# Router logits in the prologue, constants first on GpSimd, masks and output additions on VectorE: attention with routed experts on eight cores

### What is the reference?

```python
def reference(x, Wq, Wk, Wv, sim_matrix, gates, q_proj, k_proj, v_proj, o_proj):
    xn = _layernorm(x)
    s = _attn(xn, Wq, Wk, Wv)
    g = _silu(_ffn(xn, sim_matrix, gates, q_proj, k_proj, v_proj, o_proj))
    return x + s * g

def _attn(c, Wq, Wk, Wv):            # 16 heads of 64
    Q, K, V = c @ Wq, c @ Wk, c @ Wv
    alpha = softmax(Q K^T / 8)       # over ALL keys
    return where(causal, alpha, 0) @ V

def _ffn(h, ...):                    # 8 experts, head width 128
    logits = unit(h) @ unit(sim_matrix) - sigmoid(gates)
    mask = logits > 0                # or the two largest, if none is positive
    routing_weights = softmax(where(mask > 0, relu(logits), -1e9))
    q, k, v = [einsum('tc,ecd,te->td', h, w, mask) for w in (q_proj, k_proj, v_proj)]
    a = softmax(where(causal, q k^T / sqrt(128), min)) @ v
    return einsum('td,edc,te->tc', a, o_proj, mask * routing_weights)
```

### Which lines change?

- The constants (`onb`, `idb`, a new triangle `tri`, the ones columns of the values) are made by GpSimd ahead of its three first weight loads; VectorE waits for them only after the statistics of the second group.
- The router logits are no longer fill "L" in `FB`: TensorE makes them in the prologue in `PVB`, 16 tiles after the fourth projection group, then four tiles after each later one.
- `route1` stands at 1.0 unit, `rexp` at 10 (nine units on; before, four), `route2` at 12.
- Fill of the first pair starts six units in, in another order.
- Masks and `add1` move from GpSimd to VectorE's list; a mask is now a product with `tri`.
- The second pair's K and Q weights wait for 22 and 23 prologue projections in place of 24.

```diff
     if p == 0:
         ffn = [Group("E", 0, b) for b in range(3)]
-        return ([Group("L", 0, 0)] + nx[:6] + [Group("T", 0, 0)] + nx[6:12] + ffn[:1] + nx[12:15] + ffn[1:2]
-                + nx[15:20] + ffn[2:] + nx[20:])
+        return (nx[:6] + [Group("T", 0, 0)] + nx[6:8] + nx[10:12] + ffn[:1] + nx[8:10] + nx[12:14] + ffn[1:2]
+                + nx[14:20] + ffn[2:] + nx[20:])
...
-                self.pace(pair_groups(p), [], s0, s1, 0.96, wt)
+                self.pace(pair_groups(p), [], s0 + (6 if p == 0 else 0), s1, 0.96, wt)
...
-                pool.append((u + 2.1, "mask", u))
+                dve.append((u + 2.1, "mask", u))
...
-        tl = self.g_end[Group("L", 0, 0)] + 2.0
+        tl = 1.0
         act.append((tl - 20, "invr", 0))
         dve.append((tl, "route1", 0))
-        act.append((tl + 4.0, "rexp", 0))
-        dve.append((tl + 6.0, "route2", 0))
+        act.append((tl + 9.0, "rexp", 0))
+        dve.append((tl + 11.0, "route2", 0))
...
+            dve.append((max(self.first_of[(7, 0)] + 18 + 7.4 * k, kt + 24) + 0.7, "add1", k))
...
-            pool.append((ts + 0.3, "add1", k))
-            sp.append((ts + 3.0, "store", k))
+            sp.append((ta + 0.3, "store", k))
...
-        CLASS = {"evac": 0, "pve": 0, "xm": 1, "aw": 1, "gate": 1, "red": 2}
+        CLASS = {"evac": 0, "pve": 0, "xm": 1, "aw": 1, "gate": 1, "mask": 1, "red": 2}
... (gpsimd_prog)
-        self.load_w(e, "wk", 0, 1).then_inc(sem["dWk"], 16)
-        self.load_w(e, "wq", 0, 0).then_inc(sem["dWq"], 16)
-        self.load_w(e, "wv", 0, 2).then_inc(sem["dWv"], 16)
         e.memset(s.onb[:], 1.0)
         e.drain()
         e.affine_select(s.idb[:], s.onb[:], [[1, 128]], ALU.is_equal, 0.0, base=0, channel_multiplier=-1)
+        e.affine_select(s.tri[:], s.onb[:], [[1, 128]], ALU.is_ge, 0.0, base=0, channel_multiplier=-1)
...
         e.drain().then_inc(sem["g_init"], 1)
+        self.load_w(e, "wk", 0, 1).then_inc(sem["dWk"], 16)
+        self.load_w(e, "wq", 0, 0).then_inc(sem["dWq"], 16)
+        self.load_w(e, "wv", 0, 2).then_inc(sem["dWv"], 16)
... (tensor_prologue, after each projection group n)
+                if n == 3:
+                    e.wait_ge(sem["v_snn"], 1)
+                    self.tensor_router(e, range(16))
+                elif n > 3:
+                    self.tensor_router(e, range(4 * n, 4 * n + 4))
+
+    def tensor_router(self, e, tiles):
+        s, sem = self, self.sem
+        for t in tiles:
+            for ct in range(8):
+                mm = e.matmul(s.PVB[:, t * 8:t * 8 + 8],
+                              s.xnT[:, ct * 4096 + t * 128:ct * 4096 + t * 128 + 128],
+                              s.snn[:, ct * 8:ct * 8 + 8],
+                              start=(t == 0 and ct == 0), stop=(t == 31 and ct == 7), skip_group_check=True)
+            if t == 31:
+                mm.then_inc(sem["p_lg"], 1)
... (vector_prog)
+            elif kind == "add1":
+                e.drain()
+                e.wait_ge(sem[f"dXl{y % 4}"], 16 * (y // 4 + 1))
+                e.tensor_tensor(s.xs[y % 4][:, 0:896], s.xs[y % 4][:, 0:896], s.ssl[y % 4],
+                                ALU.add).then_inc(sem["v_add1"], 1)
... (vector_prologue)
-        e.wait_ge(sem["g_init"], 1)
-        e.tensor_copy(s.idf[:], s.idb[:])
...
             if g == 1:
+                e.wait_ge(sem["g_init"], 1)
+                e.tensor_copy(s.idf[:], s.idb[:])
...
+        e.wait_ge(sem["p_lg"], 1)
+        e.tensor_copy(s.lg[:], s.PVB[:, 0:256]).then_inc(sem["v_lg"], 1)
...
+    def vector_mask(self, e, u):
+        s, sem = self, self.sem
+        x = PLAN.units[u]
+        no = PLAN.mask_no[u]
+        e.wait_ge(sem["a_ex"], u + 1)
+        if no >= 2:
+            prev = [v for v, n in PLAN.mask_no.items() if n == no - 2][0]
+            e.wait_ge(sem["p_pv"], PLAN.pv_no[prev] + 1)
+        mt = s.MT[:, (no % 2) * 512:(no % 2) * 512 + 512]
+        base = (u % NEB) * 1024
+        if x.kind in "DG":
+            e.tensor_tensor(mt.rearrange("p (h t q) -> p h t q", h=2, t=2),
+                            bass.AP(s.EB, base, [[NEB * 1024, 128], [512, 2], [256, 2], [1, 128]]),
+                            bass.AP(s.tri, 0, [[128, 128], [0, 2], [0, 2], [1, 128]]), ALU.mult
+                            ).then_inc(sem["v_mk"], 1)
```

More of the change, by code:

```diff
@@ L111 @@
 Z_PER = (4, 4, 3, 3, 3, 3, 2, 0)
-QUANTA = {"Q": 8, "K": 8, "V": 8, "L": 64, "T": 2, "E": 64, "Y": 8, "A": 1, "Z": 8}
+QUANTA = {"Q": 8, "K": 8, "V": 8, "T": 2, "E": 64, "Y": 8, "A": 1, "Z": 8}
 class Plan:
@@ L265, in order_engines @@
                 assert self.g_start[g] > self.end_of[(g.p - 1, m_free)], g
-        tl = self.g_end[Group("L", 0, 0)] + 2.0
+        tl = 1.0
         act.append((tl - 20, "invr", 0))
         dve.append((tl, "route1", 0))
-        act.append((tl + 4.0, "rexp", 0))
-        dve.append((tl + 6.0, "route2", 0))
-        assert self.g_start[Group("T", 0, 0)] > tl + 8
+        act.append((tl + 9.0, "rexp", 0))
+        dve.append((tl + 11.0, "route2", 0))
+        assert self.g_start[Group("T", 0, 0)] > tl + 13
         sp.append((self.g_end[Group("T", 0, 0)] + 3, "mtst", 0))
@@ L329, in order_engines @@
             ts = when[("sg", k)]
-            sp.append((ts - 9.2 if k < 4 else max(ts - 9.2, when[("sg", k - 4)] + 3.5), "xload", k))
+            ta = when[("add1", k)]
+            sp.append((ts - 9.2 if k < 4 else max(ts - 9.2, when[("add1", k - 4)] + 3.0), "xload", k))
             sp.append((ts - 9.1, "sload", k))
             sp.append((ts - 9.0, "gload", k))
-            pool.append((ts + 0.3, "add1", k))
-            sp.append((ts + 3.0, "store", k))
+            sp.append((ta + 0.3, "store", k))
         for m in range(8):
@@ L348, in ticks @@
         if kind == "evac":
-            return {"E": 1.0, "L": 0.5}.get(y.kind, 0.78)
-        return {"pve": 0.5, "fin": 2.3 if kind == "fin" and y[0] < 7 else 1.4, "xm": 1.35, "aw": 1.35, "gate": 1.35, "sg": 0.75, "sgl": 1.1,
+            return {"E": 1.0}.get(y.kind, 0.78)
+        return {"pve": 0.5, "fin": 2.3 if kind == "fin" and y[0] < 7 else 1.4, "xm": 1.35, "aw": 1.35, "gate": 1.35, "sg": 0.75, "add1": 1.1, "sgl": 1.1, "mask": 0.5,
                 "route1": 5.0, "route2": 2.5}[kind]
     def line_up(self, items):
-        CLASS = {"evac": 0, "pve": 0, "xm": 1, "aw": 1, "gate": 1, "red": 2}
+        CLASS = {"evac": 0, "pve": 0, "xm": 1, "aw": 1, "gate": 1, "mask": 1, "red": 2}
         PATIENCE = {1: 1.5, 2: 1.8, 3: 5.0}
@@ L368, in line_up @@
             want[("sgl", m)] = [("fin", (7, m))]
+        for t in range(32):
+            want[("add1", t)] = [("sg", t)]
         for k in range(32):
@@ L453, in alloc @@
         s.onb = sb("onb", 128, BF16)
+        s.tri = sb("tri", 128, BF16)
         s.bn6 = sb("bn6", 48)
@@ L489, in alloc @@
             + ["g_init", "v_init", "v_ve", "a_rs", "v_nb", "a_xn", "p_tr", "v_ev", "p_q0", "a_q0",
-               "v_sq", "p_n2", "v_n2", "a_n2", "v_snn", "a_lna", "v_dd", "a_invr", "v_r1", "a_rx",
-               "a_gx", "p_qk", "a_ex", "p_pv", "v_rd", "g_mk", "v_pve", "v_fin", "p_fg", "v_fe",
-               "v_xm", "p_xm", "v_aw", "a_th", "v_g", "v_sg", "v_sgl", "g_add1", "v_o7", "g_y"]
+               "v_sq", "p_n2", "v_n2", "a_n2", "v_snn", "a_lna", "v_dd", "p_lg", "v_lg", "a_invr", "v_r1", "a_rx",
+               "a_gx", "p_qk", "a_ex", "p_pv", "v_rd", "v_mk", "v_pve", "v_fin", "p_fg", "v_fe",
+               "v_xm", "p_xm", "v_aw", "a_th", "v_g", "v_sg", "v_sgl", "v_add1", "v_o7", "g_y"]
         )
@@ L621, in sync_prog @@
                 if y >= 4:
-                    e.wait_ge(sem["g_add1"], y - 3)
+                    e.wait_ge(sem["v_add1"], y - 3)
                 else:
@@ L646, in sync_prog @@
                 tile = super_tiles(y // 4)[y % 4]
-                e.wait_ge(sem["g_add1"], y + 1)
+                e.wait_ge(sem["v_add1"], y + 1)
                 e.dma_start(outr[:, tile, 0:896], s.xs[y % 4][:, 0:896]).then_inc(sem[f"dO{y % 4}"], 16)
@@ L693, in gpsimd_prog @@
         e.drain().then_inc(sem["g_init"], 1)
+        self.load_w(e, "wk", 0, 1).then_inc(sem["dWk"], 16)
+        self.load_w(e, "wq", 0, 0).then_inc(sem["dWq"], 16)
+        self.load_w(e, "wv", 0, 2).then_inc(sem["dWv"], 16)
         for kind, y in PLAN.pool:
[L695 to L716, removed]
+            if kind == "wk":
                 if y == 1:
-                    e.wait_ge(sem["p_q0"], 24)
+                    e.wait_ge(sem["p_q0"], 22)
                 else:
@@ L729, in gpsimd_prog @@
                 if y == 1:
-                    e.wait_ge(sem["p_q0"], 24)
+                    e.wait_ge(sem["p_q0"], 23)
                 else:
@@ L759, in gpsimd_prog @@
                 e.dma_start(s.EW[:, y * 1024:y * 1024 + 1024], d["op"][y, :, :]).then_inc(sem["dEo"], 16)
[L760 to L764, removed]
         e.drain()
@@ L786, in tensor_prog @@
                     e.wait_ge(sem["v_pve"], PLAN.block_no[key])
+                elif first:
```

(18 more changed lines are left out.)

### Where does the old version spend its time?

One profiled execution on the slowest core, in us unless ns is written; L12 is line 12 of the kernel. 1 busy time (PEld: TensorE's weight loads), 2 busy tenths in 40 slices (PEclk: granted clock), 3 DMA queues, 4 the chain that ended last, 5 costly groups with the idle time before them and its releaser, 6 DMA issues.

```text
span 2222.9 us, 67946 instructions; the slowest of 8 cores (2210.2 to 2222.9 us)
## 1 busy us (share of the span) xinstructions
PE 1946.0 (88%) x24214; PEld 1159.6 (52%) x24214; DVE 1402.9 (63%) x5022; ACT 2057.2 (93%) x2288; POOL 300.0 (13%) x337
## 2 busy tenths in 40 slices
PE   2879999999899998999899998997778788898886
PEld 2545664566556665566545554455544444454454
DVE  4647766777677776777667776773444467755542
ACT  3679999999999999999999999998999999998998
POOL 0030000000000000000122222221000000022322
PEclk9969999999999999999999999999999999999997
DMA  7491011100011011101500000012000011288985
GB/s 181 138 94 25 14 21 21 21 16 18 16 21 21 16 21 18 21 17 21 49 4 12 7 11 9 7 16 37 12 9 4 26 51 63 66 252 227 257 252 181
DMA packets 131239, 126.24 MB, mean 57 GB/s; under 512 B 90720, under 2 KB 107360, under 8 KB 130912
## 3 DMA queue, kind: packets, MB, share of 16 engines
q1 hardware_dynamic: 79840, 107.21, 16.8%
q0 software_dynamic: 51072, 14.68, 6.8%
HBM read 103.85 MB, written 32.70 MB: 61 GB/s over the span
## 4 chain that ended last, share of the span: by engine, by line
PE 60%; ACT 19%; issue 12%; DVE 5%; DMA 2%; ACTq 0%; DVEq 0%; SPq 0%; POOL 0%; POOLq 0%
PE RG L889 21%; ACT EB L1347 18%; PE PVB L940 11%; PE FB L973 7%; PE FB L1010 5%; PE FB L1020 4%; PE FB L980 4%; PE FB L1004 3%; PE FB L1006 3%; DVE EB L1164 2%; PE RG L868 1%; DMA WS<-g_sp 1%; PE RG L843 1%; DMA MB<-mT 1%; ACT XM L1323 1%
## 5 line engine op out<-in xcount | busy, mean ns | idle before, releaser
L1347 ACT ACTIVATE EB<-RG 128x1024 bf16<-128x1024 f32 (+2 forms) x2176 | 1975.0, 1035 | 95.4 <-PE RG L889 69.1
L1164 DVE SCALAR_TENSOR_TENSOR EB<-EB 128x256 bf16<-128x256 bf16 (+3 forms) x1904 | 735.9, 435 | 182.0 <-ACT EB L1347 180.2
L889 PE MATMUL RG<-QT,KTb 64*128 64x256 bf16 (+1 forms) x2688 | 240.0, 275 | 75.9 <-ACT EB L1347 67.2
L940 PEld LDWEIGHTS PVB<-VAb,EB 128*128 128x128 bf16 x5216 | 203.7, 98 | 126.9 <-issue 104.2
L889 PE MATMUL RG<-QT,KTa 64*128 64x256 bf16 (+1 forms) x2176 | 210.9, 274 | 61.4 <-ACT EB L1347 56.0
L706 POOL TENSOR_SCALAR_AFFINE_SELECT MT<-EB 128x512 bf16<-128x512 bf16 x128 | 102.2, 799 | 1163.1 <-ACT EB L1347 1106.4
L940 PE MATMUL PVB<-VAb,EB 128*128 128x65 bf16 (+1 forms) x5216 | 247.1, 188 | 12.7 <-issue 4.5
L973 PE MATMUL FB<-xnT,WS 128*128 128x512 bf16 x896 | 246.1, 385 | 4.1 <-DVE XM L1241 1.9
L940 PEld LDWEIGHTS PVB<-VAa,EB 128*128 128x128 bf16 x4224 | 178.2, 99 | 124.0 <-issue 101.7
L1004 PE MATMUL FB<-XM,EW 128*128 128x256 bf16 x1024 | 238.8, 272 | 0.0
L1006 PE MATMUL FB<-XM,EW 128*128 128x256 bf16 x1024 | 238.6, 272 | 0.0
(11 more groups left out here) (132 smaller groups left out, 1742.3 us busy)
## 6 DMA issues: line engine op xcount, KB each, us to landing
EW<-x SPq DMA_DIRECT2D x32, 512.0 KB, 6.6
XM<-wT SPq DMA_DIRECT2D x32, 512.0 KB, 6.2
MB<-mT SPq DMA_DIRECT2D x16, 512.0 KB, 4.2
g_sp<-EW SPq DMA_DIRECT2D x32, 256.0 KB, 4.4
s_sp<-S SPq DMA_DIRECT2D x112, 64.0 KB, 1.7
KTa<-x SPq DMA_DIRECT2D x16, 448.0 KB, 7.0
VAa<-s_sp SPq DMA_DIRECT2D x32, 224.0 KB, 7.3
WS<-g_sp SPq DMA_DIRECT2D x32, 224.0 KB, 7.4
```

The lines of the kernel that those rows point to most:

```text
L889: mm = e.matmul(bank[:, h * 512 + c0:h * 512 + c0 + w], sta[64 * h:64 * h + 64, s0:s0 + 128], mov[64 * h:64 * h + 64, m0:m0 + w], start=Tr ...
L940: mm = e.matmul(s.PVB[:, o:o + w], sta, V[:, v0:v0 + w], start=(first and y == 0), stop=(end and y + 1 == len(todo)), skip_group_check=True)
L1164: op = e.scalar_tensor_tensor(a, a, 1.0, b, ALU.mult, ALU.add, accum_out=s.PART[:, col:col + 1])
L1347: e.activation(s.unit_cols(u, s.eb(u)), s.unit_cols(u, s.RG[u % 3][:, :]), AF.Exp, scale=(SC_FFN if x.kind == "F" else SC_MAIN)).then_inc( ...
```

### How long did it take before?

| | |
|---|---|
| time, median of 3 (range) | 2222.8 us (2219.93 to 2231.31) |
| the profiled execution's own time | 2224.49 us |
| its span, slowest core (cores from 2210.2) | 2222.9 us |
| TensorE matmul busy | 1946.0 us (88%) |
| VectorE busy | 1402.9 us (63%) |
| ScalarE busy | 2057.2 us (93%) |
| GpSimd busy | 300.0 us (13%) |
| exponentials of the units, ScalarE | 1975.0 us in 2176 |
| reductions, VectorE | 735.9 us in 1904 |
| chain of waits | TensorE 60%, ScalarE 19%, issue 12%, VectorE 5%, DMA 2% |

### What was predicted before the run?

ScalarE's exponentials were taken to set the pace between start-up and the last pair. The sum 2222.8 - 9 - 4 - 1 + 3 gave about 2212; masks no longer queueing behind descriptor builds made it 2210 us, range 2198 to 2222.

### Faster or slower?

Change in run time: -1.0%.

| | before | after |
|---|---|---|
| median (range) | 2227.06 us (2219.93 to 2232.64) | 2202.22 us (2195.53 to 2208.97) |
| ratio, 95% interval | | 0.9898 [0.9863, 0.9933] |
| span of the profiled execution, slowest core | 2222.9 us | 2193.8 us |
| VectorE busy | 1402.9 us (63%) | 1447.2 us (66%) |
| GpSimd busy | 300.0 us | 130.3 us |

The change makes the kernel 1.0% faster: 2222.8 x (1 - 0.9898) is 22.7 us, where 12.8 were forecast (the sum alone gives 11.0). The time, 2202.22 us, lies inside the range of 2198 to 2222. In some executions of every kernel the cores of one die show a lower granted clock and take longer; all ratios and compared times here leave those out.

What follows compares the result with a forecast made beforehand.

Steps and rivals of the forecast that it cites:

- the sum alone: Whole kernel: 2222.8 - 9 - 4 - 1 + 3, about 2212 us, before the likeliest case was put at 2210.
- some 2 more for masks that no longer queue behind weight loads: Masks on GpSimd: no longer queueing behind descriptor builds makes the likeliest case a little better, 2210 us against about 2212.
- Start-up: Prologue: constants first and the wait moved start VectorE's statistics 18 us earlier, at about 8 us; net about 9 us saved.
- the bound worked out from 108 against 254 GB/s: Start-up input: 146 GB/s more over the 20 us stretch is 2.9 MB, or 11.5 us at 254 GB/s.
- Router matmuls in the prologue: Prologue on TensorE: 256 weight loads take 9 us, of which the last two groups' 64, 2 us, lie behind the last transposes.
- Units: Score units: 4 us kept of ScalarE's 6.3 us wait for the routing chain, plus 1 us from router matmuls leaving the fill.
- the 1 us for the router matmuls taken from the fill: Fill: removing 9 us of router matmuls is worth only 1 us, because ScalarE binds there.
- Nine units on: Router exponential: nine units on, the routing chain runs while ScalarE works; 4 us of the 6.3 us wait saved.
- Masks and additions on VectorE: VectorE: 128 masks, some 50 us, and 32 additions mostly fit its gaps; later evacuations and reductions cost 3 us.
- The way to a slower kernel: Every super-tile: additions wait in VectorE's order and masks delay evacuations, 0.5 us at each of 64; 2241 us, slower 0.06.

### Why was the prediction right in kind and too small?

**Main cause.** Two small edits carry most of the gain, and the larger of them is the order of GpSimd's first statements: in the kernel before, VectorE's first statistics waited until 26.3 us for an identity matrix that GpSimd made behind three weight loads. Making the constants ahead of the weight loads, alone, took the kernel to 0.9939 [0.9917, 0.996] of before (13.6 us) and brought the first exponential from 109.4 to 98.0 us; moving the router exponential five units later, alone, to 0.9969 [0.9952, 0.9987] (6.9 us); both together to 0.9919 [0.989, 0.9947] (18.0 us). The whole change reaches 0.9898 [0.9863, 0.9933] (22.7 us). The traces agree: after is 22.3 us ahead of before at the 272nd of 2176 units, the end of the first of eight head pairs, and 26.0 us at the last. Of the 22.3 us the two edits together give 18.0. Another 3.7 us come with the logits in the prologue, the routing chain at the very start and the new order of the fill, which were moved together.

The forecast was a gain of 9 us at the start and 5 in the units, less 3 for the masks and additions, 11 in all, and some 2 more for masks that no longer queue behind weight loads. Twice the sum came, and the time stayed inside the range because the range reached 12 us to either side.

**Start-up, forecast 9 us, measured 11.2.** The reading was that VectorE waited for a constant that GpSimd made only behind three weight loads, and that of the 18 us won at the start 11.5 survive since the input then binds, less 2 us for router matmuls. With the constants moved alone the statistics start at 7.99 us, and the first exponential comes 11.4 us earlier: the bound worked out from 108 against 254 GB/s held. That is the sum's best term. The 20.69 us were read as the building of three loads' descriptors. What the traces show is a `drain` behind the loads that ended when the last of them had landed (the section on the hardware has the rows); whether building descriptors or moving the data took that time they do not say. The sum did not depend on it.

**Router matmuls in the prologue, forecast to cost 2 us, cost 1 to 2.** The 2 us were for the matmuls that stand behind the last transposes. From the end of the last transposes to the first exponential it takes 12.0 us on each of the 32 cores traced without router matmuls there, and 12.8 on each of the 32 with them: 0.8 us. The first exponential comes at 98.0 and 97.1 us in the two kernels with early constants and no router matmuls, and at 98.2 to 100.0 in the four with both. Earlier in the prologue they fill time in which TensorE waited for scaled input tiles: from 60 to 80 us it is busy for 16.98 us without them and for 19.89 with them.

**Units, forecast 4 + 1 us, measured 11.0 (8.5 by the 50th unit, 2.5 more by the 272nd).** Here the sum was mis-sized most. The forecast kept 4 us of the 6.3 that ScalarE waited for the routing chain, and with the exponential moved alone that was right: the first 50 units took 53.6 us instead of 57.6, and ScalarE's wait in front of the router exponential fell from 6.30 to 1.71 us. With early constants besides, they took 51.8. The term that was far too small is the 1 us for the router matmuls taken from the fill: with logits, chain and fill order moved as well, the first 50 units took 47.9 to 49.5 us and the next 222 took 199.7 to 202.6 instead of 203.7, 5 to 6 us in all in the units, of which the later first exponential takes back 1 to 3. The matmuls were priced by their own time, and not by what happens in the stretch around them. Two things differ there, and no run parts them.

The first is the clock. The granted clock by 20 us stretches of the kernel before (PE, PEld, DVE, ACT, POOL busy; PEclk; DMA share; GB/s):

```profile
100.00:120.00 20.00, 17.67 (x239) 11.91 (x238) 3.17 (x24) 12.35 (x16) 8.67 (x11) 0.83 0.37 34
120.00:140.00 20.00, 15.02 (x272) 10.13 (x272) 7.79 (x40) 18.93 (x22) 5.07 (x6) 0.74 1.42 128
140.00:160.00 20.00, 13.58 (x165) 7.48 (x164) 11.80 (x46) 11.46 (x15) 4.75 (x6) 0.67 1.03 99
```

and of the kernel after:

```profile
100.00:120.00 20.00, 16.14 (x152) 7.78 (x156) 12.23 (x58) 16.02 (x20) 11.34 (x13) 0.77 1.56 144
120.00:140.00 20.00, 16.93 (x199) 8.76 (x201) 12.97 (x55) 19.57 (x23) 0.88 (x1) 1.00 0.98 91
140.00:160.00 20.00, 17.73 (x245) 11.27 (x243) 15.17 (x55) 19.96 (x23) 0.87 (x1) 1.00 0.28 52
```

With the logits in the fill TensorE ran part of this stage at the lower of its two clock levels (1.2 GHz) in all three stretches, with them in the prologue in one only. From 120 to 160 us ScalarE worked 18.93 + 11.46 = 30.4 us before and 19.57 + 19.96 = 39.5 after; 6.3 of the 9.1 us between them are the wait for the routing chain.

The second is a stop of TensorE inside the row of router matmuls in the fill, described under "Open".

**Nine units on: needed only at the old place.** The forecast credited the gap's end to the exponential's distance from the chain. With the chain at the very start, an exponential four units on costs nothing that can be measured (49.4 us against 49.1 for the first 50 units, ratio 0.9909 against 0.9898). What matters there is that the chain starts at once: before, the logits were copied at 146.39 us but the chain began at 153.81, behind six reductions, the end of a block of outputs and an evacuation for which VectorE itself waited 2.49 us, and ScalarE's order did not know of that delay. TensorE in turn stood still for 6.71 us, until ScalarE freed a score ring.

**Masks and additions on VectorE, forecast to cost 3 us: no cost shown, and no gain.** With both back on GpSimd the kernel took 2200.13 us (0.9887 of before), with them on VectorE 2202.22 (0.9898). Each ratio is known to 8 us either way, so a few us to either side would not be seen. That VectorE has room for them was right. Left out was that GpSimd at work slows VectorE: the reductions took 736.5 us in sum with the masks on GpSimd and 703.6 with masks and additions on VectorE (mean 435 ns and 418), so 32.9 us of the 63.3 that the masks cost VectorE come back. The way to a slower kernel, masks and additions delaying evacuations in all 64 super-tiles for 32 us, did not come true: from the 272nd to the 1904th unit the kernels before and after differ by 1.6 us. The 2 us that the forecast added for masks that no longer queue behind weight loads have no run of their own.

**Open.** About 3 us of the first 50 units move between kernels with the same edits there. With the constants alone TensorE stops for 2.0 to 4.6 us at the 30th unit on seven of eight cores, with the exponential alone for 1.6 to 3.9 us on four, in the kernel before for 2.0 and 2.4 us on two, and with constants and exponential for 1.7 to 2.4 us on four. In the four kernels with the logits in the prologue there is none above 1.5 us in the first 50 units. At the 30th unit it stops in the middle of a row of router matmuls, and the profile names no releaser, as here with the constants alone:

```profile
129.59 0.37 PE L986 MATMUL FB<-snn,xnT 128*128 128x8 bf16 x8 [4.58 <-issue]
```

The traces point to what it waits for. The DMA records hold queues of the kind "instruction", and in all eight kernels every stop of TensorE above 1.5 us in the first 300 units that nothing releases (22 in all, 17 of them at the 30th unit, three at the 22nd, one each at the 40th and the 58th) ends 2.2 to 2.5 us after the start of a 16 KB transfer on one of these queues; these transfers come 5 to 18 us apart, so this is hardly chance. TensorE most likely ran out of loaded program while GpSimd's weight loads filled the DMA engines (share 1.42 from 120 to 140 us in the kernel before), but no run changed this. Neither this nor the lower clock was isolated, so which of them, or the order of work itself, makes the 3.7 us is not known.

### What carries over to other kernels?

Look for the first instruction on each engine that does real work and ask what it waits for: a wait of 20 us for a constant, behind a `drain` that stood behind loads of the same engine, cost 11 us at the first exponential, and moving a few statements removed it. In a planned in-order schedule a cross-engine item should be placed by when its producer will really be done, including what stands ahead of the producer, or be put where nothing is ahead. Undo large parts of a change one by one: here the moves of masks and additions, the larger half of the diff, could be undone with no loss that the runs resolve.

### What did the runs show of the hardware?

GpSimd at work slows VectorE. The same 1024-element multiplication with both inputs in SBUF takes at most 1219 ns on any core when GpSimd has neither masks nor additions to do, up to 2658 ns with the additions alone on GpSimd, and up to 2923 ns with both. The rows of the slowest core, before and then after (minimum, median, maximum, first and last start):

```profile
L1067 DVE TENSOR_TENSOR XM<-QF,XM x32: 1215/1215/2917, 1789.2 to 2151.3; 128x1024 bf16<-128x1024 bf16 x32
```

```profile
L1056 DVE TENSOR_TENSOR XM<-QF,XM x32: 1211/1215/1218, 1771.5 to 2120.5; 128x1024 bf16<-128x1024 bf16 x32
```

The median is the same and the maximum longer by 1702 ns, a little less than one addition: on GpSimd the 32 additions take 1881 to 1895 ns each in mean, and on VectorE 1092. The Trainium skill, page "SBUF — State Buffer", section "Who interferes with whom", states that a VectorE instruction with two SBUF inputs contends with a GpSimd instruction that reads SBUF, and that issue order decides which of the two is blocked. The trace agrees as far as VectorE goes: of the 32 multiplications before, 25 took 1215 to 1217 ns, one 1334 and six 2144 to 2917. That GpSimd is blocked in turn was not looked at.

A weight load issued by GpSimd shows about 0.9 us as an instruction. In the kernel before, the first three loads held up neither one another nor the `memset` behind them, but the `drain` behind the `memset` ended only when they had landed. The code has three loads, a `memset`, a `drain` and then the select:

```profile
3.48 0.88 POOL L679 DMA_DIRECT2D WS<-wv  x1
4.34 0.23 POOL L687 MEMSET onb<- 128x128 bf16 x1
```

```profile
WS<-wv POOLq DMA_DIRECT2D x1, 256.0 KB, 21.5
```

The third load, issued at 3.48 us, lands 21.5 us later, at 25.0, and the select behind the `drain` starts at 25.27. On the 16 cores traced with this order the landing lies between 24.7 and 26.8 us, and the `drain` ends 0.17 us after it each time (within 0.01). With the constants ahead of the loads nothing waits there. Whether the constants could have stayed behind the loads without this `drain` was not tried. The wait of 6.54 us in a later row of loads has no `drain` in it, but it too follows a landing: the held load starts 0.49 us after the load ahead of it has landed (153.37 and 153.86 us), and within 0.01 us the same on the other seven cores. What makes just this load of the row wait is not known.

TensorE's granted clock stayed longer at the lower level (1.2 GHz) in the kernels that interleave scores with router matmuls of 8 columns. From the first exponential to the 68th unit the eight cores spent 35.8 us there by the median in the kernel before, 32.4 with the constants moved alone, 35.8 with the exponential moved alone and 30.7 with both; with the logits in the prologue it was 6.8 us in after, 10.2 with masks and additions back on GpSimd, 8.5 with the additions alone back, and 8.5 with the exponential four units on. The two groups do not overlap: the least of the first is 20.5 us on any core, the most of the second 13.7.
